# A hundred small constant products ahead of the expert dispatch on PE

### What does this kernel compute?

```python
hn2 = _layernorm(x, ln2_g, ln2_b).reshape(-1, h)
logits = hn2 @ gate_w + gate_b
idx = jnp.argmax(logits, axis=-1)
mid = jax.nn.relu(jnp.einsum('th,ehf->etf', hn2, w1) + b1[:, None, :])
y = jnp.einsum('etf,efh->eth', mid, w2) + b2[:, None, :]
moe = y[idx, jnp.arange(hn2.shape[0])]
return x + moe.reshape(b, s, h)
```

### Which lines change?

PE's program in the second block begins with 100 products of the identity with its own first 64 columns. They write the bank into which the first counting product writes afterwards, and nobody reads what they leave. They wait for nothing and lie ahead of PE's wait for `oh`; the rest of PE's instructions keeps its order and lies 100 weight loads and 100 products later in PE's instruction stream.

```diff
         @block.tensor
         def _(pe):
+            for n in range(100):
+                pe.matmul(xt[:, 0:64], ident[:, :], ident[:, 0:64])
             pe.wait_ge(oh_ready, 1)
             pe.matmul(xt[:, 0:TILES * E], dc("before"), oh[:, :, :].rearrange("p t e -> p (t e)"))
             pe.matmul(ob[:, 0:TILES * E], dc("ones"), oh[:, :, :].rearrange("p t e -> p (t e)"))\
```

### Where does the old version spend its time?

How to read it: one execution, slowest core, us unless ns; L and a number is a source line. 1 busy time by engine, 2 the same in 40 slices (tenths; PEclk the granted TensorE clock), 3 DMA queues, 4 the chain that set the end, 5 groups by cost and what they waited for, 6 DMA issues and landing times. The chain is left out here.

```text
span 1450.5 us, 27385 instructions
## 1 busy us (share of the span) xinstructions
PE 1307.9 (90%) x7074; PEld 925.6 (64%) x7074; DVE 964.3 (66%) x6215; ACT 860.9 (59%) x2059; POOL 601.8 (41%) x752
## 2 busy tenths in 40 slices
PE   5837689999999999999999999999984599999996
PEld 2425367567666656747756665655543599998996
DVE  1496996998899799799789979953323422222222
ACT  2423468878868878887887886886872022222221
POOL 5035324335244424523533443431001367666663
PEclk9968989999999999999999999999996599999999
DMA  6201354175165245426516515627501455285551
GB/s 239 80 1 37 80 111 103 52 154 120 29 158 112 69 96 130 98 71 144 116 43 154 117 47 117 134 58 163 102 14 52 145 185 184 72 287 199 180 187 30
DMA packets 106556, 162.19 MB, mean 112 GB/s; under 512 B 36882, under 2 KB 57752, under 8 KB 102328
## 3 DMA queue, kind: packets, MB, share of 16 engines
q1 hardware_dynamic: 88328, 107.56, 31.8%
q0 software_dynamic: 18096, 53.19, 11.3%
HBM read 162.33 MB, written 47.06 MB: 144 GB/s over the span
## 5 line engine op out<-in xcount | busy, mean ns | idle before, releaser
L920 ACT ACTIVATE pt<-fr 128x512 f32<-128x512 f32 x512 | 276.9, 610 | 50.2 <-PE fr L569 47.0
L1145 DVE CUSTOM_DVE_ANT_0 over<-fr,over 128x256 f32<-128x256 f32 x512 | 197.3, 417 | 90.0 <-ACT over L930 74.1
L930 ACT ACTIVATE over<-fr 128x256 f32<-128x256 f32 x512 | 183.4, 386 | 48.6 <-PE fr L569 39.5
L569 PE MATMUL fr<-qs,ks 128*128 128x512 f32 x512 | 188.6, 453 | 4.7 <-DVE nmax L1145 2.1
L569 PE MATMUL fr<-ks,qs 128*128 128x256 f32 x512 | 177.1, 364 | 15.6 <-DVE nmax L1145 9.5
L1249 POOL TENSOR_TENSOR m<-m,e 128x1024 f32<-128x1024 f32 x32 | 75.8, 2370 | 217.2 <-DVE m L1075 217.2
L569 PEld LDWEIGHTS fr<-qs,ks 128*128 128x128 f32 x512 | 89.6, 191 | 105.3 <-issue 64.9
L569 PEld LDWEIGHTS fr<-ks,qs 128*128 128x128 f32 x512 | 98.5, 192 | 73.0 <-DVE nmax L1145 34.7
L569 PE MATMUL fr<-kd,qs 128*128 128x256 f32 x512 | 140.2, 286 | 0.0
L740 PE MATMUL ob<-pt,v 128*32 128x512 f32 x1024 | 136.9, 608 | 1.1 <-ACT pt L920 0.5
L569 PE MATMUL xs<-VW,pT 128*128 128x256 f32 x512 | 121.0, 391 | 2.3 <-ACT pT L797 0.8
(11 more groups left out here) (201 smaller groups left out, 2824.5 us busy)
## 6 DMA issues: line engine op xcount, KB each, us to landing
parts_d<-parts SPq DMA_DIRECT2D x32, 512.0 KB, 3.6
ks<-parts_d SPq DMA_DIRECT2D x128, 128.0 KB, 4.0
qs<-parts_d SPq DMA_DIRECT2D x128, 128.0 KB, 4.2
xy_d<-xy SPq DMA_DIRECT2D x32, 256.0 KB, 2.0
kd<-diff_d SPq DMA_DIRECT2D x128, 64.0 KB, 4.1
xyf<-xy_d SPq DMA_DIRECT2D x32, 256.0 KB, 4.3
rows_d<-row SPq DMA_DIRECT2D x32, 256.0 KB, 3.3
xb<-x SPq DMA_DIRECT2D x16, 256.0 KB, 2.9
```

The lines of the kernel that those rows point to most:

```text
L569: return pe.matmul(o, l, r, start=first, stop=last)
L920: act.activation(pt[:, t % 2, h, :], fr_bank(b, "st", 16 * g + n)[:, :], ACT.Exp, scale=D ** -0.5)\
L930: act.activation(over[:, (16 * g + n + 64 * b) % NREL, :], fr_bank(b, "fs", 16 * g + n)[:, S // 2:S], ACT.Relu)\
L1145: v.tensor_tensor_reduce(rest, fr_bank(b, "fs", 16 * g + n)[:, 0:S // 2], rest, 1.0, -BIG, ALU.add, ALU.max, nmax[:, g % 2, 4 * h + t:4 * ...
```

### What were the times without the change?

| | |
|---|---|
| median of 3 runs | 1453.26 us (1449.85 to 1456.57) |
| profiled execution, its time | 1452.54 us |
| its span | 1450.5 us |
| PE busy | 1307.9 us (90%), 7074 products |
| VectorE busy | 964.3 us (66%) |
| ScalarE busy | 860.9 us (59%) |
| GpSimd busy | 601.8 us (41%) |
| mean granted TensorE clock | 0.954 of full speed |

### Did it help?

New time over old: 1.026, so slower.

The changed kernel takes 1491.28 us (1488.33 to 1493.93) against 1453.24 us: 38.0 us more, a ratio of 1.026 (95% interval 1.0245 to 1.0274). Its profiled execution has a span of 1489.5 us against 1450.5 us, 39.0 us more. The forecast was slower, but by 12 us; the time lies above the stated range.

What follows compares the result with a forecast made beforehand. It took one engine-to-engine chain through the counting products as the bound. Delays of 16.9 us (low clock) and 7.6 us (rising clock), about equally likely, gave 1453 plus 12, so 1465 us, range 1456 to 1482.

Steps and rivals of the forecast that it cites:

- the place on the path: At the counting products after VectorE's oh: what delays them delays the end by as much; about 5.0 us hidden.
- the count of records: Ahead of PE's wait for oh: the 100 new products were priced as 100, at 219 ns each.
- the price of the products: Ahead of the counting products: at granted clock 0.50, 219 ns each, 100 products take 21.9 us.
- 16.9 us for a low clock: Counting products start near 1131.4 us if the clock stays at 0.50; the end moves by 16.9 us.
- 7.6 us for a rising one: New products raise PE's clock: 13.6 us, less 5.0 hidden and 1.0 for counting products; end moves 7.6 us.
- an even chance that the clock rises: At the new products: clock rising (7.6 us) or staying at 0.50 (16.9 us), held about equally likely.
- the loop's place: In the tile loop: each of 17 turns waits 2.7 us for a reload, adding 46 us; one chance in ten.

### Why was the prediction wrong?

**Main cause.** The change costs 38 us (1491.28 us against 1453.24 us) because its 100 products of F32 numbers run on PE as 200 records (executed instructions in the profile) of 214 ns at the 1.2 GHz clock. That is 42.9 us ahead of the two counting products for which VectorE, and behind it everything else, waits. About 5 us of it fall into PE's wait for the one-hot table. With the same 100 products in F32R, the kernel's other float type, each is one record and the loss was 17.1 us (1470.17 us); with those divided over PE's two waits in the dispatch it was gone (1454.58 us, a ratio of 1.0009 with an interval of 0.9995 to 1.0023). The fetching of the longer program is not the cause: with 128 columns instead of 64, as many F32 records and as many instruction packets (46) took 24.9 us.

**Right: the place on the path.** The prediction said that what delays the counting products delays the end by as much. The counting products came 38.4 us later and the span grew by 39.0 us. Nothing behind them gave any of it back: from them to the token list it was 20.42 us against 20.47 us, and from the first transpose of the tiles to PE's last product 292.95 us against 292.32 us.

**Wrong: the count of records.** The step that failed was the price of the products, "at that clock 100 take 21.9 us"; they took 42.9 us. The price of one record was right (219 ns forecast, 214 measured), the number was half of what it is. The prediction took the price from the 32 products of the dispatch that make the token list, which are in F32R and give 32 records. The identity is F32, and such a product gave two. This stood in the row of the kernel before that the prediction quoted: the first counting product, one call in the code, is there with `x2`. Likewise the first layer of a tile has 16 calls and 32 records. With 200 records at the measured price the same sum gives 42.9 less 5.0, 37.9 us, and the time 1491 us. The forecast of 12 us lay between the sums of 16.9 us for a low clock and 7.6 us for a rising one, and both counted 100 records. The forecast of 16.9 us for 100 records was itself good: the run with F32R products lost 17.1 us.

The trace shows two records to an F32 product. At the full clock a record of 128 columns took 110 ns and one of 256 columns 226 ns (16 in 3.62 us, in a tile's second layer), about two cycles a column at 2.4 GHz. The Trainium skill ("FP8 and Floating Point Precision", section "TensorE Precision Notes") says that true FP32 takes four passes through the array. The trace agrees with that: two records of about two cycles a column. At the low clock records of 40, 64 and 128 columns all took 213 to 219 ns, so up to that width the number of records sets the time there.

**Wrong: an even chance that the clock rises.** Half of the forecast's weight lay on products of 64 columns raising the clock as the first tile's products of 128 columns do. The granted clock stayed at 0.50 for all of the 42.6 us, with PE and its weight loads busy throughout. The same number of products with 128 columns raised it after about 5 us and took 24.9 us instead of 42.9. With dense numbers at 64 columns it stayed low, so the zeros of the identity are not the reason. The Trainium skill ("TensorE: Matmul & The Clock Gate", section "What's actually happening") says that the default state is throttled and that activity releases the throttle. The run with 128 columns agrees: 0.50 in its first stretches, 1.00 from 1114 us on. The changed kernel, whose profile shows PE busy without a gap for 42.6 us at 0.50, does not, if activity is what the profile counts as busy; why its products left the clock low stays open.

**Right: the loop's place.** The chance of one in ten that the loop's new place makes every turn wait did not come true: a tile still took 7.24 us from one turn to the next (1210.28 to 1217.52), the changed kernel fetched five instruction packets in the stage of the tiles, and with 100 F32R products ahead of the loop, in PE's waits, the time was that of the kernel before (1454.58 us). The Trainium skill ("Runtime: NRT & Kernel Launch", section "Instruction fetch mechanics") warns that a taken branch out of the fetched window stalls. No such stall was seen at either of these places of the loop; other places are open.

### What carries over to other kernels?

Count records and not calls when you price products: look up in the profile what one call of the same kind and type gives there (here an F32 product gave two records, an F32R product or a transpose one), and multiply by the price of a record at the clock of that stretch. A filler is free only as far as the engine's wait reaches, here 5.0 us ahead of the counting products and 18.4 us behind them. If a filler is to move code, put it into waits, and see in the count of instruction packets how far it moves it; if it is to raise the clock, see in the profile that it did.

### What did the runs show of the hardware that was not expected?

At the low clock, up to 128 columns, a record's time hardly depended on its width: 219 ns for 40 columns, 215 for 64, 213 for 128 (16 records in 3.40 us). In all three cases the weight loads filled the stretch. With 256 columns it did: the first counting product's two records took 0.96 us, about 480 ns each (1153.00 to 1153.96 us in the changed kernel).

More work was quicker: 100 F32 products of 128 columns took 24.9 us, 100 of 64 columns 42.9 us, since the clock rose under the wide ones and not under the narrow. Dense numbers at 64 columns took 42.9 us too. The gain did not last. The clock was at 0.67 on average in the stretch from 1.7 to 5.7 us behind the last counting product and at 0.50 by the token list, 18.4 us behind that product, which took 7.01 us in both.
